# Gate, up and router products moved into two row tiles, with a new order of all steps

## The diff under test

The weights of gate, up and router are laid out so that the 128 contraction rows become two halves `k` of 64 rows (feature `2d + k` in partition `d`), and each half of the partitions holds a full copy. Partitions 0 to 63 work for tokens 0 to 127 and partitions 64 to 127 for tokens 128 to 255. The input is transposed into this layout by taking every second feature of both token tiles in one transpose. A chunk is now eight products over 64 rows and 128 columns, in place of two over 128 rows and 256 columns; row tile 0 writes one bank and row tile 1 the other, so that a chunk holds both banks. The transposed input and the down product move to the bank that they share with the steps ahead of the scores. `x_sb` becomes a ring of 10, the load of the weights has 22 transfers for 7, fills fall from 76 to 46 dummy products, and the table of ticks is new for every step. Its rows are cut here to a few.

```diff
--- before.py
+++ after.py
@@ -27,185 +27,174 @@
 RING = 4
 ON_RING = 4
 X2_RING = 4
+X_RING = 10
 
 ORDER = [4, 0, 1, 2, 3]
-BANK = [1, 0, 1, 0, 1]
 
 TIMES = {
...
-    "s1_7": [412, 604, 872, 1104, 1496, 1916, 2364, 2736, 3268, 3684, 4192, 4628, 5056, 5524, 5920, 6404],
-    "exp_0": [520, 820, 1160, 1376, 1748, 2200, 2632, 3080, 3536, 4024, 4416, 5024, 5364, 5864, 6172, 6656],
-    "load_wgu": [197],
-    "gu0": [1156, 1756, 2216, 2696, 3108, 3660, 4104, 4596, 5020, 5420, 5912, 6320, 6688, 6972, 7236, 7436],
-    "tanh0": [1184, 1800, 2236, 2724, 3176, 3688, 4140, 4624, 5044, 5444, 5944, 6352, 6724, 7004, 7260, 7468],
-    "ha0": [1196, 1888, 2284, 2740, 3192, 3728, 4160, 4644, 5052, 5484, 5972, 6396, 6732, 7020, 7285, 7476],
-    "gu1": [1200, 1876, 2260, 2752, 3232, 3696, 4164, 4652, 5072, 5556, 5960, 6384, 6716, 7000, 7252, 7464],
-    "hb0": [1212, 1896, 2308, 2776, 3228, 3740, 4180, 4676, 5068, 5516, 5976, 6412, 6740, 7036, 7286, 7480],
+    "s1_7": [384, 608, 848, 1064, 1432, 1876, 2296, 2672, 3184, 3588, 4144, 4552, 4980, 5444, 5856, 6332],
+    "exp_0": [488, 748, 1088, 1340, 1736, 2140, 2600, 2980, 3420, 3928, 4368, 4868, 5384, 5800, 6172, 6664],
+    "load_wgu": [780],
+    "gu0": [1128, 1732, 2172, 2604, 3100, 3604, 4092, 4564, 4996, 5452, 5820, 6236, 6580, 6916, 7180, 7400],
+    "tanh0": [1148, 1760, 2196, 2648, 3124, 3624, 4112, 4588, 5008, 5468, 5836, 6256, 6608, 6940, 7196, 7416],
+    "ha0": [1172, 1776, 2204, 2660, 3172, 3628, 4124, 4604, 5024, 5484, 5848, 6276, 6620, 6948, 7200, 7424],
+    "hb0": [1176, 1808, 2216, 2680, 3188, 3640, 4136, 4616, 5032, 5488, 5852, 6328, 6624, 6952, 7204, 7428],
+    "gu1": [1192, 1828, 2236, 2704, 3208, 3660, 4156, 4628, 5048, 5504, 5864, 6344, 6644, 6968, 7216, 7440],
...
-FILL = {
-    "maxT": {0: 9, 2: 1}, "qk": {0: 2}, "s1_2": {0: 1, 1: 1}, "s1_3": {1: 1}, "s1_6": {2: 3, 3: 2}, "s2_3": {1: 4},
-    "s2_4": {0: 3}, "s2_5": {0: 4}, "sel1": {0: 3}, "xT": {0: 17, 3: 4, 5: 1},
-}
+FILL = {"maxT": {0: 9}, "qk": {0: 2}, "s1_2": {0: 1}, "s2_4": {0: 3}, "s2_5": {0: 4}, "sel1": {0: 3}, "xT": {0: 17}}
 FILL_SCORES = {
     ("s1", 0, 2): 1,
     ("s1", 0, 3): 1,
-    ("s1", 1, 0): 5,
-    ("s1", 1, 3): 1,
-    ("s1", 1, 4): 2,
-    ("s1", 2, 7): 1,
-    ("s1", 3, 6): 1,
     ("s2", 0, 0): 2,
     ("s2", 0, 4): 2,
     ("s2", 0, 5): 1,
-    ("s2", 1, 3): 2,
 }
-FILL_LAST = {
-    "router": {14: 1},
-}
+FILL_LAST = {}
...
@@ -266,9 +255,8 @@
         wqk_sb = sb("wqk_sb", [P, 2, P])
         wv_sb = sb("wv_sb", [P, D])
         wout_sb = sb("wout_sb", [P, D])
-        wr_sb = sb("wr_sb", [P, E])
-        wg_sb = sb("wg_sb", [P, CHUNKS, P])
-        wu_sb = sb("wu_sb", [P, CHUNKS, P])
+        wr_sb = sb("wr_sb", [P, 2, E])
+        wgu_sb = sb("wgu_sb", [P, 2, 2, CHUNKS, P])
         wd_sb = sb("wd_sb", [P, CHUNKS, D])
         bias_sb = sb("bias_sb", [P, TT, E])
         ident = sb("ident", [P, P])
...
@@ -352,21 +340,20 @@
         sc = [psum(f"sc{r}", [P, 2, TT, N]) for r in range(2)]
         pvp = psum("pvp", [P, 2, N])
         bank_a = psum("bank_a", [P, 512])
-        bank_d = [psum(f"bank_d{n}", [P, 512]) for n in range(2)]
-
-        FREE = LAST - 1
-        banks = [bank_d[0], bank_d[1], bank_a]
-
-        def bank_of(b, n):
-            return (1, 0, 2)[(CHUNKS * (b - FREE) + n) % 3] if b >= FREE else BANK[n]
-
-        def chunk_bank(b, n):
-            return banks[bank_of(b, n)]
-
+        gate_up = psum("gate_up", [P, 2, 512])
+        bank_d = [gate_up[:, n, :] for n in range(2)]
+        gates, ups = gate_up[:, :, 0:P], gate_up[:, :, P:2 * P]
+
+        def halves(tile):
+            return tile.rearrange("p (t n) -> p t n", t=TT)
+
+        proj_at = gate_up[:, 0, 0:N]
+        x3T_at = bank_a[:, 0:N]
+        common_down_at = bank_a[:, 0:N]
         down_at = {LAST - 2: pvp[:, 0, :], LAST - 1: sc[1][:, 0, 0, :]}
         last_down_at = [pvp[:, 0, 0:P], sc[1][:, 1, 0, 0:P]]
         last_x3T_at = sc[0][:, 1, 0, :]
-        last_router_at = sc[0][:, 1, 1, :]
+        last_router_at = sc[0][:].rearrange("p u c n -> p u (c n)")

         qk_dram = [nc.dram_tensor(f"qk_dram{r}", [2, STACKS, DH, 2, X, N], BF16).ap() for r in range(2)]
         pv_dram = [nc.dram_tensor(f"pv_dram{r}", [2, P, N], F32).ap() for r in range(2)]
...
@@ -491,7 +478,9 @@
             def load_x(b):
                 if b >= 4:
                     sp.wait_ge(applied[1], TT * (b - 3))
-                sp.dma_start(x_sb[b][:], x[b].rearrange("(t p) d -> p t d", p=P)).then_inc(x_load[b % 4], DMA)
+                if b >= X_RING:
+                    sp.wait_ge(add2_done, b - X_RING + 1)
+                sp.dma_start(x_sb[b % X_RING][:], x[b].rearrange("(t p) d -> p t d", p=P)).then_inc(x_load[b % 4], DMA)

             def load_minus():
                 sp.wait_ge(minus_done, 1)
...
@@ -515,14 +504,16 @@
                 sp.dma_start(bias_sb[:], src).then_inc(bias_load, DMA)

             def load_wgu():
-                sp.dma_start(wr_sb[:], Wr).then_inc(wgu_load, DMA)
-                sp.dma_start(wg_sb[:, 4, :], Sg).then_inc(wgu_load, DMA)
-                sp.dma_start(wu_sb[:, 4, :], Su).then_inc(wgu_load, DMA)
-                for e2 in range(2):
-                    es = slice(4 * e2, 4 * e2 + 4)
-                    half = slice(F * e2, F * e2 + F)
-                    sp.dma_start(wg_sb[:, 0:4, half], Wg[es].rearrange("c d f -> d c f")).then_inc(wgu_load, DMA)
-                    sp.dma_start(wu_sb[:, 0:4, half], Wu[es].rearrange("c d f -> d c f")).then_inc(wgu_load, DMA)
+                for t in range(TT):
+                    half = slice(64 * t, 64 * t + 64)
+                    sp.dma_start(wr_sb[half], Wr.rearrange("(d k) e -> d k e", k=2)).then_inc(wgu_load, DMA)
+                    for g in range(2):
+                        shared, routed = ((Sg, Wg), (Su, Wu))[g]
+                        sp.dma_start(wgu_sb[half, :, g, 4, :], shared.rearrange("(d k) f -> d k f", k=2)).then_inc(wgu_load, DMA)
+                        for e2 in range(2):
+                            for k in range(2):
+                                src = routed[4 * e2:4 * e2 + 4].rearrange("c (d k) f -> k d c f", k=2)
+                                sp.dma_start(wgu_sb[half, k, g, 0:4, F * e2:F * e2 + F], src[k]).then_inc(wgu_load, DMA)

             def load_wd():
                 sp.dma_start(wd_sb[:, 4, :], Sd).then_inc(wd_load, DMA)
...
@@ -810,60 +801,63 @@
                         pe.wait_ge(direct_norm_done, 1 + (b == LAST))
                     else:
                         pe.wait_ge(norm_done, b)
-                    turn(d_empty[0])
+                    turn(d_empty)
                     for c in range(TT):
-                        mm = pe.matmul(bank_d[0][:, c * P:(c + 1) * P], on[b % ON_RING][:, c * P:(c + 1) * P], wout_sb[:], start=True, stop=True)
+                        mm = pe.matmul(proj_at[:, c * P:(c + 1) * P], on[b % ON_RING][:, c * P:(c + 1) * P], wout_sb[:], start=True, stop=True)
                     mm.then_inc(proj_done, 1)
-                    d_empty[0] = (proj_copied, b + 1)
+                    d_empty = (proj_copied, b + 1)
                 if (b := due(tick, "x3T")) is not None:
                     fill("x3T", b)
                     pe.wait_ge(applied[3], TT * (b + 1))
-                    dst = last_x3T_at if b == LAST else bank_d[1]
+                    dst = last_x3T_at if b == LAST else x3T_at
                     if b < LAST:
-                        turn(d_empty[1])
-                        d_empty[1] = (x3T_copied, b + 1)
-                    for c in range(TT):
-                        mm = pe.transpose(dst[:, c * P:(c + 1) * P], x3[b % 2][:, c, :], ident[:])
+                        turn(a_empty)
+                        a_empty = (x3T_copied, b + 1)
+                    pairs = x3[b % 2][:].rearrange("p t (d k) -> p k (t d)", k=2)
+                    for k in range(2):
+                        mm = pe.transpose(dst[:, k * P:(k + 1) * P], pairs[:, k], ident[:])
                     mm.then_inc(x3T_done, 1)
                 if (b := due(tick, "router")) is not None:
                     fill("router", b)
                     if b == 0:
-                        pe.wait_ge(wgu_load, DMA * 7)
+                        pe.wait_ge(wgu_load, DMA * 22)
                     pe.wait_ge(x3T_copied, b + 1)
-                    dst = last_router_at if b == LAST else bank_d[1]
+                    dst = last_router_at if b == LAST else gate_up
                     if b < LAST:
-                        turn(d_empty[1])
-                        d_empty[1] = (logits_done, b + 1)
-                    for c in range(TT):
-                        mm = pe.matmul(dst[:, c * E:(c + 1) * E], x3T[b % 2][:, c * P:(c + 1) * P], wr_sb[:], start=True, stop=True)
+                        turn(d_empty)
+                        d_empty = (logits_done, b + 1)
+                    for k in range(2):
+                        for t in range(TT):
```

(123 more changed lines are left out.)

78 lines of the change are left out of this document (3 added, 75 removed), and 143 rows, old and new, of the table TIMES.

## What the kernel has to compute

```python
x = x + layernorm(attn(layernorm(x), w_qkv, w_out))
x = x + layernorm(ffn(layernorm(x), ...))

def attn(x, w_qkv, w_out):          # x: (16, 256, 128)
    q, k, v = split(x @ w_qkv)      # 16 heads of 8
    a = softmax(q @ k.T / sqrt(128))
    return (a @ v) @ w_out

def ffn(xf, Wr, Wg, Wu, Wd, Sg, Su, Sd, bias):
    logits = xf @ Wr + bias         # 8 experts
    top_v, top_i = top_k(logits, 2)
    rw = scatter(softmax(top_v))    # weight of each expert, 0 for six of them
    gate = einsum("td,edf->tef", xf, Wg)     # 8 experts x 64
    up = einsum("td,edf->tef", xf, Wu)
    eo = einsum("tef,efd->ted", silu(gate) * up, Wd)
    return einsum("te,ted->td", rw, eo) + (silu(xf @ Sg) * (xf @ Su)) @ Sd
```

## The kernel as it stood

| | value |
|---|---|
| runs (us) | 364.95, 369.83, 368.73 |
| span of the profiled execution (us) | 368.8 |
| PE (TensorE matmul) busy | 350.2 us, 95% |
| PEld (weight load) busy | 227.3 us, 62% |
| VectorE busy | 317.2 us, 86% |
| ScalarE busy | 263.0 us, 71% |
| GpSimd busy | 199.2 us, 54% |
| chain of waits, shares | PE 53%, VectorE 14%, issue 12%, GpSimd 10% |
| DMA packets | 59937, 45.63 MB |

### One profiled run, no edit

How to read it: one execution, slowest core, us unless ns; L and a number is a source line. 1 busy time by engine, 2 the same in 40 slices (tenths; PEclk the granted TensorE clock), 3 DMA queues, 4 the chain that set the end, 5 groups by cost and what they waited for, 6 DMA issues and landing times.

```text
span 368.8 us, 10013 instructions
## 1 busy us (share of the span) xinstructions
PE 350.2 (95%) x3288; PEld 227.3 (62%) x3288; DVE 317.2 (86%) x801; ACT 263.0 (71%) x501; POOL 199.2 (54%) x509
## 2 busy tenths in 40 slices
PE   8999999999999999999998999999999999997884
PEld 7856655544565556575757565656765556666674
DVE  8797688989999999999887999999999986664784
ACT  4752678689788868968876778778778878862230
POOL 7333052314664564768574464745773676757373
PEclk9999999999999999999999999999999999998999
DMA  2555866454665555355567554477365131422021
GB/s 84 139 146 133 201 182 116 132 116 130 159 179 101 161 144 134 113 116 157 132 185 165 152 120 127 129 169 175 85 178 141 29 117 39 111 63 72 4 72 43
DMA packets 59937, 45.63 MB, mean 124 GB/s; under 512 B 8983, under 2 KB 56983, under 8 KB 59887
## 3 DMA queue, kind: packets, MB, share of 16 engines
q1 hardware_dynamic: 59886, 45.00, 48.0%
HBM read 26.69 MB, written 17.81 MB: 121 GB/s over the span
## 4 chain that ended last, share of the span: by engine, by line
PE 53%; DVE 14%; issue 12%; POOL 10%; DMA 4%; ACT 3%; SPq 2%; POOLq 0%; DVEq 0%; ACTq 0%
PE pvp L688 10%; DVE mx L1080 7%; PE sc L672 6%; PE sc L656 6%; PE bank_d L847 5%; PE bank_d L873 5%; PE bank_d L695 4%; PE bank_d L848 4%; PE bank_a L741 3%; DMA den<-pv_dram 2%; DMA pv_dram<-pv_sb 2%; POOL rstd L1247 2%; POOL hidden L1333 2%; PE bank_d L815 1%; PE sc L637 1%
## 5 line engine op out<-in xcount | busy, mean ns | idle before, releaser
L1080 DVE TENSOR_REDUCE mx<-sc 128x4 f32<-128x1024 f32 x128 | 154.1, 1216 | 16.1 <-PE sc L656 15.3
L903 ACT ACTIVATE pr<-sc 128x1024 f32<-128x1024 f32 x128 | 130.7, 1024 | 24.5 <-PE sc L672 23.7
L688 PE MATMUL pvp<-pr,va 128*32 128x256 f32 x1024 | 68.5, 385 | 0.0
L847 PE MATMUL bank_d<-x3T,wg_sb 128*128 128x256 f32 x154 | 52.1, 420 | 1.6 <-DVE lg L1156 0.8
L672 PE MATMUL sc<-qs,ks 51*128 51x256 bf16 x512 | 49.7, 274 | 1.7 <-DMA qs<-mT 1.2
L656 PE MATMUL sc<-ks,qs 48*128 48x256 bf16 x512 | 49.6, 272 | 1.5 <-DVE mx L1080 1.1
L1333 POOL TENSOR_TENSOR hidden<-hidden,rwb 128x256 f32<-128x256 f32 x60 | 42.5, 734 | 12.2 <-DMA rwb<-rw_dram 12.1
L848 PE MATMUL bank_d<-x3T,wu_sb 128*128 128x256 f32 x154 | 45.8, 379 | 0.0
L688 PEld LDWEIGHTS pvp<-pr,va 128*32 128x32 f32 x1024 | 26.7, 109 | 25.1 <-issue 12.4
L1247 POOL TENSOR_TENSOR rstd<-vareps,mhalf 128x2 f32<-128x2 f32 x60 | 41.9, 698 | 0.0
L986 ACT ACTIVATE th<-bank_d 128x256 f32<-128x256 f32 x77 | 29.4, 382 | 15.3 <-PE bank_d L848 14.4
(11 more groups left out here) (145 smaller groups left out, 530.0 us busy)
## 6 DMA issues: line engine op xcount, KB each, us to landing
rwb<-rw_dram SPq DMA_DIRECT2D x30, 256.0 KB, 4.3
qk_dram<-parts SPq DMA_DIRECT2D x30, 192.0 KB, 2.6
qs<-qk_dram SPq DMA_DIRECT2D x30, 192.0 KB, 4.0
ks<-qk_dram SPq DMA_DIRECT2D x30, 192.0 KB, 4.4
qk_dram<-parts SPq DMA_DIRECT2D x30, 128.0 KB, 2.5
pv_dram<-pv_sb SPq DMA_DIRECT2D x14, 256.0 KB, 2.2
x_sb<-in_L_attn_x_dram SPq DMA_DIRECT2D x16, 128.0 KB, 2.7
qk_dram<-parts SPq DMA_DIRECT2D x30, 64.0 KB, 2.6
```

The lines of the kernel that those rows point to most:

```text
L688: mm = pe.matmul(pvp[32 * j:32 * j + 32, g, :], values[:, X * c + 4 * g + j, 32 * tt:32 * tt + 32], pr[:, k, c * N:(c + 1) * N], start=(tt ...
L847: pe.matmul(dst[:, 0:N], wg_sb[:, ORDER[n], :], x3T[b % 2][:], start=True, stop=True)
L903: nc.scalar.activation(pr[:, 2 * s:2 * s + 2, :].rearrange("p k n -> p (k n)"), sc[PAIR["s2", b, s]][:].rearrange("p u c n -> p (u c n)"), ...
L1080: nc.vector.tensor_reduce(mx[b % 2][:, :, :, s].rearrange("p c u -> p u c"), sc[PAIR["s1", b, s]][:], AX.X, ALU.max).then_inc(max_done, 1)
```

## Measured

Slower: a run takes 17.6% more time than it did.

The changed kernel takes 432.94 us, the median of four runs (431.0 to 434.6), where the kernel before takes 369.28 us beside it. The ratio is 1.176, with a 95% interval from 1.172 to 1.180: 64 us slower, far outside the 350 to 378 us that were forecast.

The account below looks back on a forecast made before the run. The prediction took TensorE to bound the kernel: 368.7 us, less 13 for array changes and 1 for dummy products, plus 2 for weight loads, 4 for held banks and 1 for the larger load, about 362 us, range 350 to 378.

Parts of the forecast that it names:

- That TensorE bounds the kernel, so that what a chunk costs on it counts almost fully: TensorE, busy 350.2 of 368.8 us, sets the pace, so the TensorE cost of 80 gate and up chunks counts almost fully.
- That the change between full array and row tiles goes at all 80 chunks, 13 us in all: At chunks with a score neighbour, dropping the array change saves 0.1 to 0.2 us each; 13 us counted over 80 chunks.
- That a weight load for each record costs little (2 us): In gate and up chunks, each record's own weight load adds at most 0.16 us per chunk, 2 us expected in all.
- The rival: Row tiles' products or f32 loads don't overlap: chunk 2.0 us against 0.96, about 450 us; slower by over 2% had 0.22.
- That a chunk's hold of both banks costs 4 us, as other work lies between: Each next chunk waits for tanh and two VectorE steps, 0.38 + 2 x 0.41 us plus queueing, mostly covered; 4 us counted.
- That the larger weight load may add 1 us: In the first block, the larger load of weights may add 1 us.

## Review

### Why the prediction was wrong

**The main cause.** The change makes each gate and up chunk hold both of its PSUM banks, from the product until the second of two VectorE steps has read it, and it drives the transposed input and the down product into the one bank that the steps ahead of the scores use. TensorE executes a fixed order, so these holds become waits, or steps have to be moved so that they don't. In the order of the kernel before, with full products, the crowded shared bank and the loss of a third bank at the end take the time from 367 us to 406 us; with row-tiled products and both banks held for each chunk as well it is 520 us, and chunks wait 43.0 us for the VectorE step of the chunk before. The new order brings this back to 433 us. In that order the steps to the changed kernel are: 367 to 411 us by the crowded bank, the lost third bank and the order together, to 420 us when each chunk holds both banks, to 433 us with row tiles. The 411 and the 420 us are single runs. The waits that are left in the changed kernel are 13.3 us of chunks for that VectorE step and 18 us of scores for DMA, the row maximum and the exponential. The two tensors that moved hardly wait for the bank there (0.1 us before the down product, 2.3 us before the transposed input, most of it for its data). That their price has turned into the other waits of the new order is argued and not shown.

**That TensorE bounds the kernel, so that what a chunk costs on it counts almost fully: the step that failed.** It was true of the kernel before (95% busy) and was carried over to a kernel whose banks are held otherwise. After the change TensorE is idle for 60.0 us in place of 18.6. With full 128-row products put back in the changed kernel, TensorE's work reckoned at full clock is 3 us more and the kernel takes 419.7 us, 13 us less.

**That the change between full array and row tiles goes at all 80 chunks, 13 us in all: seen rightly at one place, sized wrongly.** From a score group over a chunk to the next score group it is 1.12 us with row tiles at the cheapest places and 1.39 us with full products at the same place in the order. But 40 of the 80 chunks stand between two score groups, the median there is 1.28 us, and ahead of a down product the row-tiled chunk takes 1.09 us where the full one takes 0.97. Over the kernel, in the same order, TensorE's busy time reckoned at full clock is 343.3 us with row tiles and 346.0 us with full products: 3 us and not 13. That the engine pays for a change to or from row tiles is what the Trainium skill says too (TensorEngine Tiling (Array Packing), Key Properties): changing the tiling mode drains TensorE. By that rule, the trace agrees on both sides, with 0.22 us before a chunk in place of 0.32 behind scores, and 1.09 us in place of 0.97 ahead of the down product.

**That a weight load for each record costs little (2 us): held, as far as the rows show.** The rival, that the f32 loads or products of the two tiles don't overlap and a chunk takes 2.0 us, gave 450 us and so came nearer to the time, but not by its mechanism: over 66 chunks at full clock with no wait behind them the 16 products take 0.99 us on average to the start of the next product, and full products in the same order 1.03 us. A time close to a rival's doesn't confirm the rival.

**That a chunk's hold of both banks costs 4 us, as other work lies between: the term that was mis-sized most.** Its links were read rightly (tanh 0.38 us, two steps of 0.41 us each), but not what an order has to give up so that they are hidden. At the end of the program no other work is left and each chunk takes 2.64 us, 1.48 of them idle; five such waits are 7.4 of the 13.3 us. Banks by turns in place of both held, with full products and the new order, took 410.8 us against 419.7, so the hold costs 9 us there. In an order made for chunks that overlap, 114 us lie between banks by turns with full products (406 us) and both banks held with row tiles (520 us); most of it can't be the products, as chunks wait 43.0 us there for the VectorE step against 4.6. The prediction also left out altogether, and so put at nothing, that two tensors move to the shared bank. Each alone, moved in the kernel before, costs 8 us (the transposed input) and 13 us (the down product), and two banks in place of three for the chunks of the last two samples cost 5 us, each with the few steps that had to be put off for it. The Trainium skill names the risk (TensorEngine Tiling (Array Packing), Gotcha 1: PSUM Pressure): row tiles write to different banks, so row tiling raises the pressure on PSUM. These runs agree.

**That the larger weight load may add 1 us: near enough, for a reason that wasn't seen.** Its 22 transfers hold the issuing queue for 15 us and the first tanh comes at 86.3 us, 12.3 us later than before. But with the transfers in earlier gaps of the queue the first tanh comes at 80.5 us and the kernel still takes 430.8 us.

**The clock.** The prediction didn't speak of it. TensorE is at 1.2 GHz for 63 us of the changed kernel and for 4.4 us of the kernel before. Half speed makes 24 us of TensorE's busy time in the changed kernel more than in the one before. With 119 dummy products in the waits the stretches at 1.2 GHz were 28 us, and the time stayed at 431.2 us. So no price of the clock was shown; that it has one, hidden behind the cost of the dummy products, stays possible.

**What stays open.** 12 of the 39 us that the crowded bank and the lost third bank cost in the old order, what the put-off steps cost by themselves, how the 44 us in the new order divide between the banks and the order, and most of the 13 us between row-tiled and full products in the new order (two kernels, one of them timed once). A better order for row-tiled chunks may exist; none was looked for.

### What to carry to other kernels

Ahead of the busy share of an engine, list for every PSUM bank who writes it, what frees it and how long that takes, before and after the change: a product that is cheaper on TensorE but holds twice the banks can cost an order of work more than it gives. A trace of the kernel before shows only the waits of its own plan of banks; steps that move to another bank are to be priced by what holds that bank, even where they show no wait today. And where a chunk's consumers are a chain on other engines, two banks by turns can be worth more than the time saved inside the chunks (here 9 us against 3 us).

### What the runs showed of the hardware

- Two row tiles of 64 rows take f32 products and their weight loads in parallel: 16 loads of 64x128 in 0.97 us (0.06 us each), where 20 full-array loads took 2.31 us (0.12 us each), and the 16 products take 0.89 to 0.90 us to the next score group at the cheapest places.
- A row-tiled chunk is cheaper than a full one ahead of row-tiled scores (0.90 against 1.07 us) and dearer ahead of a full-array product (1.09 against 0.97 us).
- A transfer of weights for 64 partitions kept the issuing queue for about 0.64 us (four in 2.58 us, for three of the four groups of four; the other took 3.65 us), as the timeline of the DMA-issuing queue shows:

```profile
59.76 2.58 SPq L516 DMA_DIRECT2D wgu_sb<-in_L_ffn_Wg_dram  x4
```

- The granted clock fell to its lower level during or just behind waits of TensorE of 2.4, 2.6 and 3.0 us in the three stretches shown. A mean clock of 0.967 in place of 0.926, reached with 119 dummy products, left the time where it was (431.2 against 432.9 us).
